# Four cross-attention layers: new order tables for all five engines, an earlier copy of the context, two warming products fewer

**Profile.** The page is one execution under the profiler, slowest core; times in us unless marked ns, Lnnn a source line. Parts: engine busy times, 40 slices in busy tenths (PEclk is TensorE's granted clock), DMA queues, the critical chain, the costliest instruction groups (busy, mean ns, idle before and its releaser), DMA issues.

```text
span 413.7 us, 7103 instructions
## 1 busy us (share of the span) xinstructions
PE 400.4 (97%) x2832; PEld 305.3 (74%) x2832; DVE 350.2 (85%) x450; ACT 248.4 (60%) x401; POOL 217.8 (53%) x177
## 2 busy tenths in 40 slices
PE   6999999999999999999999999999999999999997
PEld 3877775767665556675787867877489768999997
DVE  3568999999989999988899999988869897997850
ACT  4575783645566477677776876564546746544461
POOL 0345544796474455735764676263864145561640
PEclk9899999999999999999999999999999999999999
DMA  7231020010000000002220020101100000000000
GB/s 276 87 103 53 2 76 2 0 27 1 0 2 0 2 0 2 25 26 77 65 65 2 0 53 0 52 2 52 28 24 25 2 2 2 14 13 14 13 27 27
DMA packets 8680, 12.85 MB, mean 31 GB/s; under 512 B 942, under 2 KB 3451, under 8 KB 8648
## 3 DMA queue, kind: packets, MB, share of 16 engines
q1 hardware_dynamic: 8472, 12.02, 9.7%
q10 hardware_dynamic: 176, 0.39, 0.2%
HBM read 11.35 MB, written 1.05 MB: 30 GB/s over the span
## 4 chain that ended last, share of the span: by engine, by line
PE 87%; DVE 5%; ACT 5%; DMA 1%; SPq 1%; issue 1%; DVEq 0%
PE ps L606 20%; PE ps L657 17%; PE ps L617 16%; PE ps L483 9%; PE ps L677 9%; PE ps L585 5%; PE ps L635 2%; PE ps L561 2%; PE ps L509 2%; DVE prob L927 2%; PE ps L527 1%; DVE mx L917 1%; DMA w_sb<-in_w 1%; ACT m_hi L741 1%; PE ps L642 1%; ACT vw L764 1%
## 5 line engine op out<-in xcount | busy, mean ns | idle before, releaser
L927 DVE TENSOR_TENSOR prob<-ps,mx 128x539 f32<-128x539 f32 (+1 forms) x128 | 96.3, 795 | 7.6 <-PE ps L617 1.5
L775 ACT COPY pT<-ps 128x512 f32<-128x512 f32 x128 | 68.6, 588 | 53.7 <-PE ps L617 52.8
L917 DVE TENSOR_REDUCE mx<-ps 128x16 f32<-128x1232 f32 x64 | 92.2, 1440 | 3.8 <-PE ps L585 2.2
L934 DVE TENSOR_REDUCE tot<-prob 128x16 f32<-128x1232 f32 x64 | 91.2, 1426 | 2.4 <-ACT prob L791 2.2
L1044 POOL TENSOR_TENSOR prob<-prob,rec 128x1024 f32<-128x1024 f32 x48 | 91.7, 1911 | 0.0
L1042 POOL TENSOR_TENSOR rest<-prob,rec 128x208 f32<-128x208 f32 x48 | 26.4, 551 | 112.1 <-DVE rec L936 102.4
L657 PE MATMUL ps<-pT,vw 128*128 128x512 f32 (+1 forms) x160 | 76.1, 599 | 0.8 <-ACT pT L781 0.8
L617 PEld LDWEIGHTS ps<-vectors_sb,prob 128*128 128x128 f32 (+1 forms) x544 | 60.8, 140 | 17.4 <-issue 13.9
L617 PE MATMUL ps<-vectors_sb,prob 128*128 128x128 f32 (+1 forms) x544 | 71.5, 274 | 1.0 <-ACT vw L755 0.6
L791 ACT ACTIVATE prob<-prob 128x1232 f32<-128x1232 f32 x48 | 59.2, 1239 | 19.7 <-DVE prob L927 19.5
L606 PE MATMUL ps<-m_hi,xT_hi 128*128 128x512 f32 x144 | 56.4, 391 | 1.1 <-DVE prob L927 1.0
(11 more groups left out here) (113 smaller groups left out, 584.0 us busy)
## 6 DMA issues: line engine op xcount, KB each, us to landing
w_sb<-in_w SPq DMA_DIRECT2D x36, 256.0 KB, 2.6
xT<-in_x SPq DMA_DIRECT2D x4, 256.0 KB, 5.5
out_x<-out_sb SPq DMA_DIRECT2D x7, 128.0 KB, 1.8
ctx_sb<-in_ctx ACTq DMA_DIRECT2D x1, 308.0 KB
w_sb<-in_w SPq DMA_DIRECT2D x2, 128.0 KB, 2.1
vectors_sb<-in_vectors SPq DMA_DIRECT2D x1, 205.5 KB, 4.5
out_x<-out_sb SPq DMA_DIRECT2D x2, 64.0 KB, 1.5
pT<-in_ranks ACTq DMA_DIRECT2D x1, 70.1 KB
```

What stands on the lines that cost most here:

```text
L775: last = nc.scalar.copy(to[:, 4 * i:4 * i + 4], ps[:, bank + i].rearrange("p (c n) -> p c n", n=P))
L917: nc.vector.tensor_reduce(mx[:, t % RING], by_heads, AX.X, ALU.max).then_inc(s_max, 1)
L927: nc.vector.tensor_tensor(by_head(prob[:, t % RING])[:, heads], by_heads[:, heads], mx[:, t % RING, heads].unsqueeze(2).to_broadcast([P, n ...
L934: nc.vector.tensor_reduce(tot[:, t % RING], by_head(prob[:, t % RING]), AX.X, ALU.add).then_inc(s_sum, 1)
```

**Old kernel.**

| | before |
|---|---|
| median time of 3 runs | 415.23 us |
| the profiled execution's own time | 415.44 us |
| its span in the trace | 413.7 us |
| TensorE (PE) busy | 400.4 us, 97% |
| VectorE (DVE) busy | 350.2 us, 85% |
| ScalarE (ACT) busy | 248.4 us, 60% |
| GpSimd (POOL) busy | 217.8 us, 53% |
| chain that ended last | PE 87%, DVE 5%, ACT 5%, DMA 1% |

**Task.**

```python
q, k, v = x @ Wq, ctx @ Wk, ctx @ Wv            # split in 16 heads
logits = einsum('bhqd,bhkd->bhqk', q, k) * HEAD_DIM ** -0.5
logits += col_bias                              # -20 * (1 - mask) in four key columns
out = einsum('bhqk,bhkd->bhqd', softmax(logits), v)
x = out.reshape(B, HW, 1024) @ Wo + bo + x
...
x = _L0(...); x = _L1(x, ...); x = _L2(...); x = _L3(...)
```

**Change tried.** The four tables are replaced: TensorE, ScalarE, VectorE and GpSimd do the same steps in another order, and the slots of PSUM follow TensorE's order. In ScalarE's table `ctx0.0` comes after two weight pieces of layer 0 where it came after five, in VectorE's after one where it came after two. TensorE's `m0.0` comes after two `k` steps where it came after three. Of the two pairs of warming products in front of the transposes one product each is left out. The first `v` part waits for the context's low part by itself. The words move by a few places through all four layers; the tables' beginnings and the other lines:

```diff
 TENSOR_ORDER = """
-ctx0.0 marks0.0 k0.0 k0.1 k0.2 m0.0 k0.3 m0.1 m0.2 m0.3 m0.4 m0.5 m0.6 m0.7 v0.0 scores0.0 v0.1 scores0.1 v0.2 v0.3
-scores0.2 vw0.0 others0.0 scores0.3 turn0.0 vw0.1 vw0.2 scores0.4 turned0.0 turn0.1 turn0.2 turn0.3 scores0.5 vw0.3
+ctx0.0 marks0.0 k0.0 k0.1 m0.0 k0.2 k0.3 m0.1 m0.2 m0.3 m0.4 m0.5 m0.6 m0.7 v0.0 scores0.0 v0.1 scores0.1 v0.2 v0.3
+scores0.2 vw0.0 vw0.1 scores0.3 vw0.2 others0.0 vw0.3 scores0.4 turn0.0 turn0.1 turn0.2 turn0.3 scores0.5 turned0.0
...
 SCALAR_ORDER = """
-split0.wk0 split0.wk1 split0.wk2 split0.wk3 split0.wq0 ctx0.0 x0.0 x0.1 k0.0 k0.1 x0.2 split0.wq1 k0.2 m0.0 split0.wv0
+split0.wk0 split0.wk1 ctx0.0 split0.wk2 split0.wk3 split0.wq0 k0.0 x0.0 x0.1 x0.2 k0.1 m0.0 split0.wq1 split0.wv0 k0.2
...
 VECTOR_ORDER = """
-split0.wk0 sides0.0 split0.wk1 ctx0.0 split0.wk2 split0.wk3 k0.0 marks0.0 k0.1 k0.2 m0.0 k0.3 m0.1 m0.2 m0.3 m0.4 m0.5
+split0.wk0 sides0.0 ctx0.0 split0.wk1 split0.wk2 split0.wk3 k0.0 marks0.0 k0.1 m0.0 k0.2 k0.3 m0.1 m0.2 m0.3 m0.4 m0.5
...
 GPSIMD_ORDER = """
-split0.wq0 split0.wq1 x0.0 split0.wv0 split0.wv1 split0.wv2 split0.wv3 x0.1 split1.wk0 x0.2 sum0.0 sum0.1 split1.wv0
+scale1.0 split0.wq0 split0.wq1 split0.wv0 x0.0 x0.1 split0.wv1 split0.wv2 split0.wv3 split1.wk0 split1.wv0 sum0.0
...
             pe.wait_ge(s_zero, 1)
-            keep_warm(2)
+            keep_warm(1)
             pe.wait_ge(s_idx, 32)
             pe.wait_ge(s_marked, 1)
...
-            keep_warm(2)
+            keep_warm(1)
...
             def v(l, p):
                 bank = take("v", l, p)
                 wait_split(l, "wv", p)
+                if p == 0:
+                    pe.wait_ge(s_dve, BY_DVE["ctx", 0, 0, 0])
```

More of the change, by code:

```diff
@@ L111 @@
 TENSOR_ORDER = """
-ctx0.0 marks0.0 k0.0 k0.1 k0.2 m0.0 k0.3 m0.1 m0.2 m0.3 m0.4 m0.5 m0.6 m0.7 v0.0 scores0.0 v0.1 scores0.1 v0.2 v0.3
-scores0.2 vw0.0 others0.0 scores0.3 turn0.0 vw0.1 vw0.2 scores0.4 turned0.0 turn0.1 turn0.2 turn0.3 scores0.5 vw0.3
-k1.0 turn0.4 scores0.6 turn0.5 turn0.6 turn0.7 out0.0 scores0.7 out0.1 turn0.8 turn0.9 out0.2 scores0.8 out0.3 out0.4
-out0.5 scores0.9 turn0.10 turn0.11 out0.6 out0.7 turn0.12 scores0.10 turn0.13 turn0.14 v1.0 newx0.0 turn0.15
-scores0.11 out0.8 out0.9 sums1.0 out0.10 scores0.12 turn0.16 turn0.17 out0.11 out0.12 scores0.13 turn0.18 turn0.19
@@ L117 @@
[L117 to L121, removed]
@@ L122 @@
-turn1.14 vw1.1 vw1.2 turn1.15 scores1.11 o1.3 sums1.3 turn1.16 turn1.17 scores1.12 vw1.3 k2.0 turn1.18 scores1.13 o1.4
-o1.5 turn1.19 turn1.20 proj1.1 scores1.14 turn1.21 turn1.22 k2.1 k2.2 scores1.15 turn1.23 k2.3 m2.0 o1.6 m2.1 m2.2
-o1.7 m2.3 m2.4 o1.8 m2.5 m2.6 m2.7 v2.0 turn1.24 scores2.0 turn1.25 v2.1 turn1.26 turn1.27 scores2.1 v2.2 v2.3
-scores2.2 turn1.28 turn1.29 proj1.2 turn1.30 scores2.3 turn1.31 turn2.0 o1.9 o1.10 o1.11 scores2.4 turn2.1 turn2.2
-vw2.0 vw2.1 scores2.5 turn2.3 turn2.4 others2.0 proj1.3 scores2.6 turn2.5 turn2.6 vw2.2 vw2.3 turned2.0 scores2.7
@@ L127 @@
[L127 to L136, removed]
@@ L137 @@
-out3.17 turn3.22 rows3.2 out3.18 out3.19 scores3.15 turn3.23 turn3.24 out3.20 out3.21 turn3.25 out3.22 turn3.26
-rows3.3 out3.23 turn3.27 turn3.28 turn3.29 out3.24 out3.25 turn3.30 turn3.31 out3.26 out3.27 out3.28 out3.29 out3.30
-out3.31
+ctx0.0 marks0.0 k0.0 k0.1 m0.0 k0.2 k0.3 m0.1 m0.2 m0.3 m0.4 m0.5 m0.6 m0.7 v0.0 scores0.0 v0.1 scores0.1 v0.2 v0.3
+scores0.2 vw0.0 vw0.1 scores0.3 vw0.2 others0.0 vw0.3 scores0.4 turn0.0 turn0.1 turn0.2 turn0.3 scores0.5 turned0.0
+k1.0 turn0.4 turn0.5 scores0.6 turn0.6 turn0.7 v1.0 out0.0 scores0.7 out0.1 out0.2 turn0.8 turn0.9 scores0.8 out0.3
@@ new lines @@
+out0.4 out0.5 scores0.9 turn0.10 out0.6 turn0.11 turn0.12 scores0.10 turn0.13 turn0.14 turn0.15 out0.7 vw1.0
+scores0.11 turn0.16 turn0.17 out0.8 out0.9 newx0.0 scores0.12 out0.10 out0.11 turn0.18 turn0.19 scores0.13 out0.12
+out0.13 out0.14 turn0.20 scores0.14 turn0.21 turn0.22 turn0.23 out0.15 turn0.24 scores0.15 sums1.0 out0.16 out0.17
+turn0.25 out0.18 scores1.0 turn0.26 out0.19 newx0.1 scores1.1 turn0.27 out0.20 turn0.28 out0.21 out0.22 scores1.2
+turn0.29 sums1.1 out0.23 turn0.30 scores1.3 turn0.31 turn1.0 turn1.1 out0.24 out0.25 scores1.4 out0.26 out0.27 out0.28
@@ new lines @@
+scores1.5 turn1.2 turn1.3 out0.29 turn1.4 turn1.5 scores1.6 out0.30 out0.31 turn1.6 scores1.7 turn1.7 newx0.2 turn1.8
+sums1.2 turn1.9 scores1.8 o1.0 o1.1 turn1.10 turn1.11 scores1.9 o1.2 turn1.12 proj1.0 newx0.3 scores1.10 turn1.13
+turn1.14 vw1.1 vw1.2 vw1.3 scores1.11 turn1.15 turn1.16 turn1.17 o1.3 o1.4 scores1.12 sums1.3 k2.0 turn1.18 scores1.13
+o1.5 turn1.19 turn1.20 proj1.1 turn1.21 scores1.14 turn1.22 k2.1 k2.2 scores1.15 turn1.23 k2.3 m2.0 o1.6 m2.1 m2.2
+m2.3 m2.4 o1.7 m2.5 m2.6 o1.8 m2.7 v2.0 turn1.24 scores2.0 turn1.25 v2.1 turn1.26 turn1.27 scores2.1 v2.2 v2.3
@@ new lines @@
+scores2.2 turn1.28 turn1.29 proj1.2 turn1.30 scores2.3 turn1.31 turn2.0 o1.9 o1.10 o1.11 scores2.4 turn2.1 turn2.2
+vw2.0 vw2.1 scores2.5 turn2.3 turn2.4 vw2.2 proj1.3 scores2.6 turn2.5 turn2.6 others2.0 vw2.3 turn2.7 scores2.7
+turn2.8 out2.0 out2.1 out2.2 scores2.8 turn2.9 turn2.10 out2.3 turn2.11 turned2.0 scores2.9 out2.4 out2.5 out2.6
+turn2.12 scores2.10 turn2.13 turn2.14 turn2.15 out2.7 turn2.16 scores2.11 k3.0 k3.1 scores2.12 out2.8 turn2.17 out2.9
+turn2.18 out2.10 scores2.13 out2.11 turn2.19 out2.12 turn2.20 scores2.14 turn2.21 out2.13 k3.2 k3.3 scores2.15
@@ new lines @@
+turn2.22 turn2.23 out2.14 out2.15 m3.0 m3.1 out2.16 out2.17 out2.18 m3.2 m3.3 out2.19 m3.4 m3.5 out2.20 out2.21 m3.6
+m3.7 out2.22 out2.23 turn2.24 scores3.0 turn2.25 turn2.26 v3.0 turn2.27 scores3.1 turn2.28 v3.1 v3.2 turn2.29
+scores3.2 v3.3 turn2.30 others3.0 turn2.31 scores3.3 rows3.0 out2.24 vw3.0 vw3.1 scores3.4 turn3.0 out2.25 turn3.1
+out2.26 turn3.2 scores3.5 turn3.3 out2.27 out2.28 out2.29 scores3.6 out2.30 turn3.4 turn3.5 out2.31 scores3.7 turn3.6
+turn3.7 out3.0 turned3.0 turn3.8 scores3.8 turn3.9 out3.1 vw3.2 vw3.3 scores3.9 turn3.10 turn3.11 out3.2 out3.3
@@ L140 @@
+scores3.10 turn3.12 out3.4 turn3.13 out3.5 out3.6 out3.7 scores3.11 turn3.14 turn3.15 out3.8 turn3.16 turn3.17
+scores3.12 rows3.1 out3.9 out3.10 out3.11 scores3.13 turn3.18 turn3.19 out3.12 out3.13 out3.14 out3.15 scores3.14
+turn3.20 turn3.21 out3.16 out3.17 out3.18 rows3.2 out3.19 scores3.15 turn3.22 turn3.23 out3.20 turn3.24 out3.21
+out3.22 out3.23 turn3.25 turn3.26 out3.24 out3.25 turn3.27 turn3.28 out3.26 turn3.29 turn3.30 turn3.31 out3.27 rows3.3
+out3.28 out3.29 out3.30 out3.31
 """
 SCALAR_ORDER = """
-split0.wk0 split0.wk1 split0.wk2 split0.wk3 split0.wq0 ctx0.0 x0.0 x0.1 k0.0 k0.1 x0.2 split0.wq1 k0.2 m0.0 split0.wv0
@@ L143 @@
[L143 to L162, removed]
@@ L163 @@
-turn3.22 exp3.14 rows3.2 turn3.23 turn3.24 exp3.15 turn3.25 turn3.26 rows3.3 turn3.27 turn3.28 turn3.29 turn3.30
-turn3.31
+split0.wk0 split0.wk1 ctx0.0 split0.wk2 split0.wk3 split0.wq0 k0.0 x0.0 x0.1 x0.2 k0.1 m0.0 split0.wq1 split0.wv0 k0.2
+k0.3 m0.1 m0.2 m0.3 m0.4 m0.5 m0.6 m0.7 split0.wv1 split0.wv2 v0.0 split0.wv3 exp0.0 v0.1 v0.2 v0.3 exp0.1 split1.wk0
+split1.wv0 vw0.0 vw0.1 exp0.2 vw0.2 others0.0 vw0.3 turn0.0 turn0.1 exp0.3 x0.3 turn0.2 turn0.3 split2.wk0 split2.wk1
+turned0.0 k1.0 exp0.4 turn0.4 turn0.5 turn0.6 turn0.7 exp0.5 v1.0 exp0.6 turn0.8 exp0.7 exp0.8 turn0.9 turn0.10
@@ new lines @@
+split2.wk2 split2.wk3 turn0.11 turn0.12 turn0.13 turn0.14 exp0.9 vw1.0 turn0.15 turn0.16 turn0.17 exp0.10 newx0.0
+exp0.11 exp0.12 turn0.18 turn0.19 turn0.20 turn0.21 turn0.22 turn0.23 exp0.13 exp0.14 sums1.0 turn0.24 exp0.15
+turn0.25 turn0.26 newx0.1 exp1.0 turn0.27 turn0.28 turn0.29 exp1.1 sums1.1 split2.wq0 turn0.30 turn0.31 turn1.0 exp1.2
+exp1.3 turn1.1 exp1.4 turn1.2 turn1.3 turn1.4 turn1.5 exp1.5 turn1.6 exp1.6 turn1.7 newx0.2 turn1.8 turn1.9 sums1.2
+exp1.7 exp1.8 turn1.10 turn1.11 o1.2 turn1.12 newx0.3 exp1.9 turn1.13 turn1.14 vw1.1 vw1.2 vw1.3 newx1.0 turn1.15
@@ new lines @@
+exp1.10 turn1.16 exp1.11 turn1.17 sums1.3 k2.0 exp1.12 turn1.18 o1.5 turn1.19 turn1.20 turn1.21 turn1.22 exp1.13 k2.1
+k2.2 turn1.23 split2.wq1 k2.3 m2.0 split2.wv0 split2.wv1 m2.1 m2.2 split2.wv2 m2.3 m2.4 m2.5 m2.6 m2.7 exp1.14 v2.0
+split2.wv3 turn1.24 turn1.25 exp1.15 v2.1 turn1.26 split3.wk0 turn1.27 o1.8 exp2.0 v2.2 v2.3 exp2.1 turn1.28 turn1.29
+newx1.1 turn1.30 turn1.31 split3.wk1 turn2.0 exp2.2 newx1.2 exp2.3 split3.wk2 turn2.1 turn2.2 vw2.0 vw2.1 exp2.4
+turn2.3 turn2.4 o1.11 vw2.2 exp2.5 turn2.5 turn2.6 others2.0 vw2.3 exp2.6 turn2.7 newx1.3 turn2.8 turn2.9 turn2.10
@@ new lines @@
+exp2.7 split3.wk3 exp2.8 split3.wq0 turned2.0 turn2.11 turn2.12 turn2.13 turn2.14 exp2.9 exp2.10 turn2.15 turn2.16
+k3.0 k3.1 turn2.17 exp2.11 turn2.18 turn2.19 exp2.12 turn2.20 newx2.0 exp2.13 turn2.21 k3.2 k3.3 turn2.22 turn2.23
+split3.wq1 split3.wv0 split3.wv1 m3.0 m3.1 exp2.14 exp2.15 m3.2 newx2.1 m3.3 m3.4 m3.5 m3.6 m3.7 split3.wv2 turn2.24
+turn2.25 turn2.26 turn2.27 v3.0 exp3.0 turn2.28 v3.1 split3.wv3 v3.2 exp3.1 turn2.29 v3.3 turn2.30 turn2.31 others3.0
```

(37 more changed lines are left out.)

**Forecast.** TensorE was taken to bound the kernel, busy for 400.4 of the span's 413.7 us. The sum was 415.2 − 2.9 (start) − 0.6 (layers) = 411.7 us, with a range of 409.3 to 414.2 us.

**Outcome.** Faster: a run takes 0.71% less time than it did.

The changed kernel takes 411.66 us (median of 4 runs, 411.52 to 412.52) where the kernel before takes 415.31 (4 runs); the ratio is 0.9929, with a 95% interval of 0.9908 to 0.9951. The profiled execution took 411.71 us with a span of 409.8. That is 3.65 us faster.

What follows compares the result with a forecast made beforehand.

Steps and rivals of the forecast that it cites:

- The first k product can begin at about 8.1 to 8.6 us: Kernel start: with the context cast behind the second weight piece, the first k product begins 2.7 to 3.2 us earlier.
- one warming product less takes 0.98 us off the way to the transposes: Kernel start: one product less in each warming pair saves about 0.98 us; transposes end before 6.5 us or little later.
- This stretch goes at VectorE's pace as well: Behind the first k product: eight VectorE low parts at 0.81 us each; little counted of the clock's up to 1.5 us.
- The row I had taken for the pace of the stretch: Chain behind the first k product: row read as eight m steps' low parts, 0.81 us each on VectorE.
- 2.9 us at the start: Before the layers: the gain counted for the earlier context cast and first k product, with only a little for the clock.
- 0.6 us for fewer waits in the layers: Four layers: 0.6 us gained from fewer waits, as TensorE has only a few us of idle time left there.
- The feared way: Layers: new order adds TensorE waits, 0.1 us at each of 64 tiles, 6.4 us, giving 418.7 us; chance of slower 0.08.

**Why the prediction came true, and where its steps did not.**

The kernel went from 415.31 to 411.66 us, and 411.7 had been forecast. The direction, the place and the moved step that makes the gain were right. How the gain is made up was not: the start was overrated by 0.9 us in one term and underrated by 1.5 us in another, the layers were overrated by 0.2, and the traces' 3.9 us are 3.65 between the medians. That the sum came out to within 0.1 us is luck.

**The main cause.** ScalarE's cast of the context and VectorE's low part of it stand ahead of the later weight pieces. With this put back alone in the changed kernel the time was 415.13 us, ratio 1.0001 to the kernel before; with it made alone in the kernel before, 412.8 us, ratio 0.9942, two thirds of the gain. It works in two ways. The first k product comes 2.00 us earlier, at 9.31 instead of 11.31 us. And TensorE no longer stands idle for 2.66 us ahead of it, so its granted clock stays at 1.00, where it was 0.52 over the first 13 products: another 1.5 us. Together these are the 3.5 us by which the first tile's maximum is earlier.

**"The first k product can begin at about 8.1 to 8.6 us."** Wrong by about 0.9 us: it began at 9.31. The step that failed was that one warming product less takes 0.98 us off the way to the transposes. The price was right for products at the faster pace. But with fewer products TensorE stayed at its slower pace for longer: the one product that remained took 2.06 us, where the two had taken 1.96, and the transposes took 1.24 us instead of 0.70. They ended at 7.49 us instead of 7.56. With both products put back into the changed kernel, the span of the profiled execution was 409.8 us, the same, though the median was 412.1 us; whether leaving them out saves some tenths in most executions stays open.

**"This stretch goes at VectorE's pace as well", so that the clock gives little.** Wrong. The chain of waits of the kernel before, from the first k product on:

```profile
11.31 6.86 PE ps L483 x36
18.17 0.61 PE ps L509 x6
18.79 1.90 PE ps L483 x12
...
20.71 0.68 ACT kT_hi L724
21.38 1.22 ACT m_hi L741 x2
22.60 0.52 ACT w_hi L711
23.12 0.62 ACT m_hi L741
```

To the end of the fourth k part, at 20.68 us, it runs on TensorE alone. Then ScalarE's casts set the pace for 3.0 us, and VectorE has one low part of an m step on it, 0.81 us, not eight. With two more warming products in TensorE's idle time in the kernel before, so that the clock stayed up, and no order changed, the time fell by 1.4 us (ratio 0.9967, 0.9952 to 0.9982) and the first maximum came 1.06 us earlier although the first k product was 0.48 us later: the full 1.5 us. The row I had taken for the pace of the stretch was this one low part, from its end.

**"2.9 us at the start."** Too small: 3.5 us, by the two points above, minus 0.9 and plus 1.5. Of this, 0.8 us hangs on the rest of the new order, which the prediction didn't price: with the copy early and the products out, but all else in the old order, the first k product came as early, at 9.33 us, and the lead at the first maximum was only 2.68 us. ScalarE then casts two pieces of x, which lands at 11.5 us, ahead of the first k part, and TensorE waits 0.61 us for a low part behind it. The changed kernel casts the k part first. That this exchange gives the 0.8 us is read from the traces and was not tried alone.

**"0.6 us for fewer waits in the layers."** About 0.4 us: the lead grows from 3.53 us at the first maximum to 3.9 us at the end of the span. With the copy put back it grew from 0.32 to 0.7 us, and with the products put back from 3.50 to 3.9. In the four traced kernels with the old order in the layers it grew by about 0.1 us or less. So the growth is the new order's own. The feared way, 0.1 us more at each tile, did not come: the lead swung between 0.66 and 4.69 us, and no loss stayed. Which of the many moved steps give the 0.4 us was not tried.

**What to carry to other kernels.**

When an engine's first large stretch of work waits for a chain over other engines, look at the order of that chain's casts first: a cast that stands behind pieces whose DMA has not landed costs its wait once, and then a second time if TensorE stands idle so long that its clock falls. Price matmuls at the pace they will run at after the change; warming work left out may be paid back in slower work behind it. And when one engine is brought forward, look for the next cast in line that still waits for a later load.

**What the runs showed of the hardware that was not expected.**

The clock of the kernel before seems not to have fallen in every execution. On one chip, its 6 executions with a mean granted clock of 1.000 had a median of 413.65 us, its 19 with 0.996 one of 415.41 us; on another chip 10 at 1.000 had 413.54 and 6 at 0.996 had 415.26. The profiled execution, with its 3.35 us at 0.52, has a mean of 0.996; none at 1.000 was profiled. So part of the gain, about 1.7 us, is one that the kernel before had by chance in some executions, and against those the kernel after is only about 1.9 us faster. Of the kernel after, all 4 executions were at 1.000, and of the kernel with the bridged idle time all 10, with a median of 413.87 us. TensorE's idle time ahead of the k products was 2.66 us (kernel before) and 1.74 us (copy put back in the kernel after) in the two traces in which the granted clock fell, and 1.13, 0.66 us and less in those in which these products kept the faster pace. In the one with 1.74 us the clock fell only at about 12.1 us, 1.1 us after the work had begun again. The stretches that show about 0.5 are the lower of the two levels, 1.2 GHz, where 1.00 is 2.4. The Trainium skill says the same on its page "TensorE: Matmul & The Clock Gate", Part 1, "What's actually happening": a gate lets pass either half or all of the clock's pulses, by how busy TensorE has been. The trace agrees on two levels, with 0.257 us from one k product to the next at the lower and 0.142 at the higher.

The column of the granted clock does not show the first slow stretch. It reads 1.00 from the first product on in the traces of before and after. Yet before, the first two warming products took about 1.8 us each and the later ones about 1.0, and after, all three took 2.0 to 2.1. With only the two products left out of the kernel before, it reads 1.00 up to 16.95 us while the k products took 0.46 us each, and the mean of that execution is 1.000 at 416.54 us. There, as far as the trace shows, the slow pace of the start lasted into the k products, so the 1.63 us for which TensorE stood idle ahead of them say nothing on when the clock falls. At the very start of a kernel the pace has to be read from the durations of the matmuls.
